# Half of the next batch's value projection moved between the scores of heads 0, 1 and those of heads 2, 3

## The edit

`project_v` now makes one half (128 rows) of the value projection. In a turn, half 0 is issued at step g = -2, behind the scores of heads 0 and 1, and half 1 at step g = -1, behind the scores of heads 2 and 3; before, both were issued at step g = -1. The order on the other engines is as it was.

```diff
+        V_IN = {-2: 0, -1: 1}
         QK_IN = {1: 0, 3: 1, 5: 2, 6: 3}
...
-            def project_v(b):
-                pe.wait_ge(ht_lo, TB * b + TB)
-                for t in range(TB):
-                    rows_projection(hTh, hTl, V_, t)
+            def project_v(b, t):
+                if t == 0:
+                    pe.wait_ge(ht_lo, TB * b + TB)
+                rows_projection(hTh, hTl, V_, t)
...
-            project_v(0)
+            for t in range(TB):
+                project_v(0, t)
...
                     for h in (2 * g, 2 * g + 1):
                         if 0 <= h < H:
                             probs_T(b, h)
-                    if g == -1 and proj:
-                        project_v(b + 1)
+                    if g in V_IN and proj:
+                        project_v(b + 1, V_IN[g])
```

## The computation

```python
x = x + _L0_attn_ref(_layernorm(x), ...)      # the part that the change touches
x = x + _L0_xattn_ref(ctx_2048, ctx_2048, _layernorm(x), ...)
x = x + _L0_ffn_ref(_layernorm(x), ...)

def _L0_attn_ref(x, Wq, bq, Wk, bk, Wv, bv, Wo, bo):
    q, k, v = proj(Wq, bq), proj(Wk, bk), proj(Wv, bv)      # proj: x @ W.T + b, split into heads
    scores = jnp.einsum('bhqd,bhkd->bhqk', q, k) / math.sqrt(D)
    scores = jnp.where(causal[None, None], -jnp.inf, scores) + _alibi_bias(S)[None]
    probs = jax.nn.softmax(scores, axis=-1)
    out = jnp.einsum('bhqk,bhkd->bhqd', probs, v)
    return out.transpose(0, 2, 1, 3).reshape(B, S, E) @ Wo.T + bo
```

## Baseline

| | |
|---|---|
| median of 3 runs | 1005.17 us (1003.66 to 1006.29) |
| profiled execution, time | 1002.4 us |
| profiled execution, span | 1000.7 us |
| mean granted TensorE clock | 0.921 |
| TensorE busy, whole span | 874.2 us (87%) |
| VectorE busy, whole span | 616.8 us (62%) |
| TensorE busy, 60 to 380 us (attention) | 298.32 of 320 us |
| VectorE busy, 60 to 380 us | 238.58 of 320 us |
| TensorE's waits at scores for VectorE's reads, 60 to 380 us | 14.1 us in 8 waits, longest 3.9 us |
| TensorE's waits at probability transposes for VectorE, 60 to 380 us | 7.5 us in 13 waits |

### Profiler output for the unedited kernel

One profiled execution on the slowest core, in us unless ns is written; L12 is line 12 of the kernel. 1 busy time (PEld: TensorE's weight loads), 2 busy tenths in 40 slices (PEclk: granted clock), 3 DMA queues, 4 the chain that ended last, 5 costly groups with the idle time before them and its releaser, 6 DMA issues.

```text
span 1000.7 us, 17328 instructions
## 1 busy us (share of the span) xinstructions
PE 874.2 (87%) x5242; PEld 707.5 (71%) x5243; DVE 616.8 (62%) x1811; ACT 351.3 (35%) x959; POOL 337.7 (34%) x359
## 2 busy tenths in 40 slices
PE   3989998989999997599888998494799999999993
PEld 3877776777777775466555666364699999998893
DVE  6577867686866867379998889787222222222221
ACT  3364635464545654122222122130133333323331
POOL 5100100000100000477776764220344554464433
PEclk9999989899899987699999999695699999999997
DMA  9000000000000060257788888798768878865544
GB/s 342 12 2 1 2 1 2 0 0 0 0 1 2 2 252 1 89 201 261 280 301 275 283 291 290 289 339 325 273 198 271 262 187 259 280 142 121 114 84 94
DMA packets 44738, 153.39 MB, mean 153 GB/s; under 512 B 5392, under 2 KB 5392, under 8 KB 44048
## 3 DMA queue, kind: packets, MB, share of 16 engines
q1 hardware_dynamic: 30176, 121.57, 33.3%
q0 software_dynamic: 8896, 20.98, 10.8%
q10 hardware_dynamic: 5616, 10.23, 2.8%
HBM read 87.92 MB, written 64.83 MB: 153 GB/s over the span
## 4 chain that ended last, share of the span: by engine, by line
PE 54%; DMA 18%; DVE 12%; issue 9%; POOL 2%; SPq 2%; ACT 2%; DVEq 0%; POOLq 0%; ACTq 0%
PE ps L1274 15%; PE ps L1537 15%; DMA split_weights<-xlo 9%; PE ps L1558 8%; DMA split_down<-dlo 6%; PE ps L1331 4%; PE ps L1344 3%; PE ps L1530 2%; DVE sc L941 2%; PE ps L1284 1%; PE ps L1358 1%; PE ps L1548 1%; ACT sc L714 1%; DVE sc L925 1%; DVE hn L897 1%
## 5 line engine op out<-in xcount | busy, mean ns | idle before, releaser
L1436 PE MATMUL ps<-kv,strip 128*128 128x320 f32 x640 | 183.9, 449 | 20.6 <-DMA strip<-kern_rows 11.3
L1436 PEld LDWEIGHTS ps<-kv,strip 128*128 128x128 f32 x640 | 124.8, 197 | 79.6 <-issue 30.5
L1537 PE MATMUL ps<-whl,xgTh 128*128 x624 | 156.9, 334 | 4.2 <-issue 2.2
L714 ACT ACTIVATE sc<-sc,nm 128x128 f32<-128x128 f32 (+1 forms) x256 | 112.8, 445 | 23.7 <-DVE nm L929 23.4
L1537 PEld LDWEIGHTS ps<-whl,xgTh 128*128 128x128 f32 x624 | 108.2, 191 | 13.9 <-issue 12.4
L1229 DVE TENSOR_TENSOR guTl<-ps,guTh 128x384 fp32r<-128x384 f32 x39 | 21.8, 558 | 143.7 <-ACT guTh L828 143.7
L1537 PE MATMUL ps<-whl,xgTl 128*128 x312 | 101.5, 325 | 0.0
L501 POOL TENSOR_TENSOR rs<-ve,mhalf 128x2 f32<-128x2 f32 x16 | 11.4, 714 | 264.0 <-DVE ve L892 264.0
L1331 PE MATMUL ps<-kT,qT 32*128 32x128 f32 (+1 forms) x512 | 71.2, 368 | 15.9 <-DVE mx L925 15.9
L1558 PE MATMUL ps<-wd,guTh 128*128 (+1 forms) x234 | 82.9, 409 | 1.5 <-DVE guTl L1229 1.5
L560 POOL TENSOR_TENSOR kv<-cx 128x1280 f32 (+1 forms) x32 | 74.3, 2336 | 18.9 <-PE ps L1436 18.3
(11 more groups left out here) (182 smaller groups left out, 1784.9 us busy)
## 6 DMA issues: line engine op xcount, KB each, us to landing
whl<-split_weights SPq DMA_DIRECT2D x32, 704.0 KB, 7.3
wd<-split_down SPq DMA_DIRECT2D x16, 768.0 KB, 11.8
split_weights<-xhi SPq DMA_DIRECT2D x16, 704.0 KB, 6.2
split_weights<-xlo SPq DMA_DIRECT2D x16, 704.0 KB, 7.1
slot_rows<-yo ACTq DMA_DIRECT2D x39, 256.0 KB, 2.9
strip<-kern_rows SPq DMA_DIRECT2D x32, 256.0 KB, 4.8
cx<-ctx_rev SPq DMA_DIRECT2D x1, 6144.0 KB, 18.7
draw<-w_down SPq DMA_DIRECT2D x8, 768.0 KB, 4.3
```

The costliest lines, as they stand in the source:

```text
L714: ins = act_e.activation(s_t, s_t, ACT.Exp, bias=nm[:, h, t:t + 1], accum_out=sums[:, h, t:t + 1])
L1436: mm = pe.matmul(convolved(r)[:, B * lo:B * lo + B, 0:PAIRS], strip[:, r, P * (lo - m):P * (lo - m) + P], kv[:, r, B * m:B * m + B, :], st ...
L1537: mm = pe.matmul(ps[:, bank_w, 0:F], rows[:, r % 2, c, :], whl[:, bass.ds(e, 1), m, part, F * c:F * c + F].squeeze(1), start=(c == 0 and i ...
```

## A guess before measuring

TensorE was taken to set attention's pace, losing time to a gap and slower clock at each turn's start. Seven turns gaining 31 us, less 2 us given back, led to 976 us, range 968 to 990.

## On the chip

New time over old: 0.9721, so faster.

| | before | after |
|---|---|---|
| median | 1004.41 us (4 runs, 999.29 to 1006.29) | 975.52 us (4 runs, 974.02 to 976.73) |
| ratio to before, 95% interval | | 0.9721 [0.9695, 0.9746] |
| span of the profiled execution | 1000.7 us | 974.8 us |
| mean granted TensorE clock, whole span | 0.921 | 0.938 |
| TensorE's waits at scores for VectorE's reads, attention | 15.9 us in 10 waits | 4.2 us in 5 waits |

A forecast was written before the change was run, and what follows sets the result against it.

The forecast's parts named there:

- the sum for attention: Attention, seven turns carrying a projection: 3 severe at 5.2 us, 2 mild at 3.8, plus 5 and 3, gain 31 us.
- Half the projection (2.75 us) covers the gap of 1.57 us: Start of each attention turn: 12 value-projection matmuls, 2.75 us, fill TensorE's 1.57 us wait; input hTl is ready by then.
- The clock stays at full: Attention, behind the turn's first gap: granted clock expected to stay full instead of falling to 0.50 for 6 us.
- a gain of 5 us: Turn behind the loop's branch, which waits 3.9 us: some 1.1 us stay idle, gain put at 5 us.
- Two pairs of scores at 0.93 us and 24 matmuls at 0.23 us make 7.3 us per turn: First scores to those of heads 4 and 5: 7.3 us, against 12.52 us, or 11.17 us in a mild turn.
- the two mild ones: Two attention turns with a shorter stretch before, 11.17 us against 12.52 us; each forecast to gain 3.8 us.
- The first turn gains 3 us: First attention turn: forecast gain of 3 us.
- VectorE's path to the divided probabilities (3.3 us): Scores of heads 2, 3 to divided probabilities of heads 0, 1: 3.3 us under 4.6 us of TensorE work, no new wait.
- VectorE's slack is used up: Behind the divide in attention: slack of some 5 us is used up, a few tenths per turn return, 2 us taken off.
- Later stages move along: All stages after attention start behind it and move with it; no loss there was put in the forecast.
- The strongest way to a slower kernel: Attention: late heads 2, 3 delay VectorE and ScalarE, clock falls elsewhere; 0.7 us lost in 7 turns, 1010 us; slower 0.03.

## Afterwards

### Why the prediction was right in sum, and which of its terms were off

The prediction was 976 us, the measured median 975.52 us, against 1004.41 us before. That the two agree to half a microsecond is in part luck: the sum for attention, 31 us, was 3.5 us too large, a loss of 2 us was taken off that did not occur, the 1.7 us that later stages gave back were not in it, and the medians differ by about 3 us more than the profiled executions, in which the change gained 25.9 us.

**The main cause.** At the start of each batch's turn TensorE waited 1.57 us (1.12 us in the first turn, 3.94 us behind the loop's branch) until VectorE had read the first two heads' scores, and behind the wait (behind the branch already during it) the granted clock fell to 0.50, the 1.2 GHz level, for some 3 us in three of the turns and almost 7 us in four, so that much of the value projection ran at half rate. VectorE came late because it first finished work of the previous batch: in a run with part of that work put behind its reads the wait was 0.73 us. With half the projection between the two pairs of scores there is work for TensorE in that time. Over the seven turns that carry a projection the stretch from the first scores to those of heads 4 and 5 went from 85.0 to 57.4 us. Of these 27.5 us, 14.7 are idle time and 12.9 the clock. The clock's part is shown by a run in which nothing was moved and 12 matmuls of extra work were put into the gap: the granted clock stayed at 1.00 in all these stretches, and the kernel took 996.04 us instead of 1004.63 (ratio 0.9914, interval 0.9884 to 0.9944), faster by 8.6 us with 84 matmuls more. The added work is 19.0 us in these stretches and covers 14.7 us of idle time, so that with the clock as before they would have grown by some 4.4 us; they shrank by 10.1.

The Trainium skill, "TensorE: Matmul & The Clock Gate", section "HAM oscillation — how this bites in real kernels", describes a loop in which each round waits for a transfer, starts cold and pays the clock's transition again. The trace agrees in kind, with VectorE's reads in place of the transfer and with shorter waits, 1.57 us where the page's are about 3 to 5 us: a fall to 0.50 once per turn, 12.9 us of clock time won back in all.

Point by point:

- *Half the projection (2.75 us) covers the gap of 1.57 us, its input is ready.* Right in five of the six later turns, where the gap is gone. In the first turn TensorE waited 0.55 us for the input, which the prediction had not.
- *The clock stays at full.* Right in six turns of seven. In the turn behind the loop's branch 1.00 us of the gap was left (1.1 was forecast) and the clock fell behind it, to 0.65 over 4 us. The stretch took 10.82 us, 3.35 less than before; **the prediction gave this turn a gain of 5 us, and that term was mis-sized**, the largest miss in the sum.
- *Two pairs of scores at 0.93 us and 24 matmuls at 0.23 us make 7.3 us per turn.* Mis-sized: it took 7.66 us. The terms themselves add up to 7.4 us. The rest goes by at the changes between scores and projection, some 0.1 us at each: a projection half measured from its first start to the next scores is 2.95 to 2.99 us, not 2.75. The three turns that lost most gained 4.8 to 5.1 us instead of 5.2, and the two mild ones 3.5 instead of 3.8, 1.4 us less in sum.
- *The first turn gains 3 us.* Mis-sized: 2.4 us; the wait of 0.55 us for the input is most of the difference.
- *VectorE's path to the divided probabilities (3.3 us) stays hidden behind 4.6 us of TensorE's work.* Right: in turn 4 it took 3.5 us from the start of the scores of heads 2 and 3 to the end of the divide, and the transposes began after 4.7 us without a wait.
- *VectorE's slack is used up, and 2 us come back later in the turns.* Wrong: nothing came back. Turn 1 as a whole went from 45.58 to 42.08 us, just the 3.5 us that its start had gained, and over all seven turns the whole turns gained the same 27.5 us as their starts. The 2 us taken off for this stood in for the mis-sized terms above: the sum before it was 31 us, measured 27.5.
- *Later stages move along.* Nearly: of 27.6 us at the mixer's start 25.9 reached the end of the profiled span. The mixer gave back more than the 1.7 us: from the first to the last of its most frequent matmuls it is 203.4 us before and 205.5 after, and in them TensorE's waits for transferred strips grew from 11.3 to 15.1 us. Why they grew was not tested.

The strongest way to a slower kernel, heads 2 and 3 late and the clock falling elsewhere, was real in part for another split: with both halves of the projection ahead of the scores of heads 2 and 3 the kernel took 989.06 us, slower than the changed kernel but still faster than the one before, as a new gap of 0.73 to 0.82 us stood ahead of the next scores and the clock fell behind it in four of the six later turns. With one half left behind the second pair of scores the six later turns have no such gap, and the first has one of 0.20 us.

### What to carry to other kernels

Price a gap of the busiest engine by what runs behind it too: read the granted clock of the stretch after the gap, since here it added nearly as much again (14.6 us) as the idle time itself (16.8 us). When work is moved to fill a gap, leave enough of it behind the next dependent step to cover that step's own round trip, here one half on either side of the second pair of scores. And sum starts to starts, not matmul spacings: the changes between kinds of work cost about 0.1 us each.

### What the runs showed of the hardware that was not expected

- Gaps far below those of the kernel before made the clock fall, but not each time. With VectorE's reads put first the gap was 0.73 us in five turns of one execution; the clock fell in three of them (0.83 over the stretch, 10.3 us) and stayed at 1.00 in two (8.7 us). Eight executions of that kernel spread from 991.14 to 999.77 us. A gap of 1.00 us in the changed kernel was followed by a fall, one of 0.98 us in the kernel with the extra matmuls, at the same place in the loop, was not. All gaps of 1.57 us ahead of a projection were followed by one, at the gap's end or within 1.5 us of it. So the length of the gap alone does not tell whether the clock falls; what does was not tested.
- Extra, useless matmuls made the kernel faster: 84 of them, 19.0 us of work by the differences of the stretches (10.38 against 7.66 us per turn, seven turns), for 8.6 us less in all.
- VectorE stands still for 2.24 us at the loop's branch (172.80 to 175.04 us in the kernel before), waiting for nothing that the profile shows:

```profile
175.04 0.06 DVE L881 MEMSET carrier<- 128x1 f32 x1 [2.24 <-issue]
```

TensorE's gap behind the branch is longer than those of the other turns by about as much: 3.94 against 1.57 us in the kernel before, 2.93 against 0.73 us with the reads put first. That is why half a projection does not fill it.
